# A binary convolution with group norm: the last affine piece moved behind the next packing, and the DMA queue ordered pair by pair

**Profiler page.** The page is one execution under the profiler, slowest core; times in us unless marked ns, Lnnn a source line. Parts: engine busy times, 40 slices in busy tenths (PEclk is TensorE's granted clock), DMA queues, the critical chain, the costliest instruction groups (busy, mean ns, idle before and its releaser), DMA issues.

```text
span 540.4 us, 6683 instructions
## 1 busy us (share of the span) xinstructions
PE 486.6 (90%) x2313; PEld 405.0 (75%) x2313; DVE 499.5 (92%) x533; ACT 460.1 (85%) x260; POOL 375.9 (70%) x338
## 2 busy tenths in 40 slices
PE   0049999999999999999999999999999999999993
PEld 0048778888787778878777888787778888887882
DVE  1467999999999999999999999999999999999775
ACT  5498989999999999999999999999899898989620
POOL 1145867877777788777777887777778767676990
PEclk9999999999999999999999999999999999999997
DMA  8999396899999999999999999999999999997556
GB/s 297 427 428 420 163 370 288 330 401 415 419 411 422 383 423 401 423 420 418 422 396 424 397 421 404 422 428 393 427 389 424 403 424 426 409 398 305 240 206 271
DMA packets 28400, 206.54 MB, mean 382 GB/s; under 512 B 3664, under 2 KB 3664, under 8 KB 20176
## 3 DMA queue, kind: packets, MB, share of 16 engines
q1 hardware_dynamic: 27792, 206.12, 93.7%
q10 hardware_dynamic: 576, 0.00, 0.1%
HBM read 103.35 MB, written 102.76 MB: 381 GB/s over the span
## 4 chain that ended last, share of the span: by engine, by line
DVE 72%; issue 11%; PE 9%; DVEq 1%; ACT 0%
DVE xt L464 23%; DVE tuples L426 20%; DVE xt L456 19%; DVE pk L448 8%; PE conv L354 8%; DVE group L441 1%; PE conv L363 1%; DVEq L67 1%; ACT bot L307 0%; DVEq L462 0%; DVEq L446 0%; DVE chan L432 0%; PE small L341 0%; DVEq L454 0%; DVEq L439 0%
## 5 line engine op out<-in xcount | busy, mean ns | idle before, releaser
L354 PE MATMUL conv<-pk,wT 128*128 128x448 f32 x2016 | 461.4, 382 | 21.3 <-DVE xt L456 13.1
L354 PEld LDWEIGHTS conv<-pk,wT 128*128 128x128 f32 x2016 | 377.3, 190 | 77.0 <-issue 32.3
L246 POOL TENSOR_SCALAR xt<-xt,xscale,xbias 128x1568 f32<-128x1568 f32 x128 | 224.5, 1772 | 3.3
L298 ACT ACTIVATE s<-xt,group 128x3136 fp8e4<-128x3136 f32 x64 | 182.9, 2904 | 40.4 <-DVE group L441 40.4
L464 DVE SCALAR_TENSOR_TENSOR xt<-bot,oscale,xt 128x1792 f32<-128x1792 f16 x64 | 144.6, 2259 | 0.0
L456 DVE SCALAR_TENSOR_TENSOR xt<-conv,oscale,xt 128x1792 f32<-128x1792 f32 x64 | 116.0, 1813 | 10.1 <-PE conv L363 10.1
L448 DVE SCALAR_TENSOR_TENSOR pk<-s 128x1568 fp32r<-128x1568 fp8e4 x64 | 115.8, 1811 | 4.2 <-ACT s L298 4.2
L426 DVE BATCH_NORM_STATS2 tuples<-xt 128x6 f32<-128x448 f32 x224 | 119.3, 598 | 0.0
L307 ACT ACTIVATE bot<-conv 128x1792 f16<-128x1792 f32 x64 | 93.3, 1458 | 19.5 <-PE conv L354 19.5
L286 ACT ACTIVATE junk<-xt 128x3136 fp8e4<-128x3136 f32 x32 | 90.2, 2819 | 7.1 <-DMA xt<-in_x_dram 4.8
L254 POOL TENSOR_TENSOR spread<-chan,place 128x24 f32<-128x24 f32 x32 | 7.6, 239 | 126.1 <-issue 106.1
(11 more groups left out here) (38 smaller groups left out, 33.5 us busy)
## 6 DMA issues: line engine op xcount, KB each, us to landing
xt<-in_x_dram SPq DMA_DIRECT2D x64, 1568.0 KB, 15.6
out_dram<-xt SPq DMA_DIRECT2D x64, 896.0 KB, 8.3
out_dram<-xt SPq DMA_DIRECT2D x64, 672.0 KB, 10.1
xt<-in_L_conv_weight_dram SPq DMA_DIRECT2D x1, 576.0 KB, 4.6
bn<-in_L_conv_gamma_dram ACTq DMA_DIRECT2D x1, 0.5 KB, 4.8
bn<-in_L_conv_beta_dram ACTq DMA_DIRECT2D x1, 0.5 KB, 9.1
bn<-in_L_conv_bn_mean_dram ACTq DMA_DIRECT2D x1, 0.5 KB, 12.5
bn<-in_L_conv_bn_var_dram ACTq DMA_DIRECT2D x1, 0.5 KB, 15.8
```

Source lines behind the costliest of these rows:

```text
L246: pool.tensor_scalar(part, part, xscale[:, h:h + 1], xbias[:, h:h + 1], ALU.mult, ALU.add)\
L298: act.activation(s[:, h, :, :].rearrange("c h w -> c (h w)"), xt[n % NB][:, h, :], ACT.Sign, saturate=False, scale=-1.0, bias=group[n % 2] ...
L354: last = pe.matmul(conv[:, c, 0:CHUNK], wT[:, t, :], pk[n % 2][:, c * ROWS + ky:(c + 1) * ROWS + ky, kx:kx + W], start=(t == 0), stop=(t = ...
```

**Old kernel.**

| what | value |
|---|---|
| time, median of 3 runs | 541.37 us (540.25 to 541.71) |
| profiled execution | 542.23 us, span 540.4 us |
| VectorE (DVE) busy | 499.5 us, 92% |
| TensorE (PE) matmul busy | 486.6 us, 90% |
| ScalarE (ACT) busy | 460.1 us, 85% |
| GpSimd (POOL) busy | 375.9 us, 70% |
| granted TensorE clock, mean | 0.995 |
| DMA moved | 206.54 MB, mean 382 GB/s |
| chain that ended last | DVE 72%, issue 11%, PE 9% |
| loads, 1,568 KB each | median 15.6 us from issue to landing |
| stores of 896 KB | median 8.3 us |
| stores of 672 KB | median 10.1 us |

**Task.**

```python
# x: (64, 128, 56, 56) f32; weight: (128, 128, 3, 3)
def _gn(v, G=32, eps=1e-5):            # group norm, 4 channels a group
    ...
    return ((g - m) / jnp.sqrt(s + eps)).reshape(v.shape)

def _L0_conv_ref(x, weight, gamma, beta, bn_mean, bn_var):
    residual = x
    out = binary_activation(x)          # sign(x) in the forward pass
    out = binary_conv3x3(out, weight)   # weights: mean(|w|) * sign(w)
    out = batchnorm_inference(out, gamma, beta, bn_mean, bn_var)
    return out + residual

x = x + _L0_conv_ref(_gn(x), ...)
```

**Change tried.** GpSimd waits, before the last of the four affine pieces of pair n, until VectorE has packed the first half of pair n + 1. SyncE's queue had two pairs in a turn, with the loads of two pairs behind the stores; now it has one pair in a turn: the last stores of pair n - 1, the two loads into the buffer that they free, and then the first stores of pair n.

```diff
-            for n in range(0, P + 2, 2):
-                for m in (n, n + 1):
-                    if there(m - 1):
-                        store_first(m - 1, 1)
-                        store_second(m - 1, 1)
-                    if there(m):
-                        store_first(m, 0)
-                        store_second(m, 0)
-                for m in (n + NB - 1, n + NB):
-                    if NB <= m < P:
-                        load(m, 0)
-                        load(m, 1)
+            for n in range(P + 1):
+                if there(n - 1):
+                    store_first(n - 1, 1)
+                    store_second(n - 1, 1)
+                if n >= 1 and there(n + NB - 1):
+                    load(n + NB - 1, 0)
+                    load(n + NB - 1, 1)
+                if there(n):
+                    store_first(n, 0)
+                    store_second(n, 0)
...
             def scale(n, h):
                 pool.wait_ge(signed, 2 * n + h + 1)
                 for q in range(JP):
+                    if h == 1 and q == JP - 1 and there(n + 1):
+
+                        pool.wait_ge(packed, PKN * (n + 1) + 1)
                     part = xt[n % NB][:, h, q * JN:(q + 1) * JN]
```

**Outcome.** Change in run time: +7.8%.

The change made the kernel slower: a median of 583.80 us (580.22 to 585.48, four runs) against 541.54 us before (540.25 to 541.95), a ratio of 1.0776 with a 95% interval of 1.0722 to 1.0829. The profiled execution after took 580.22 us, with a span of 578.5 us.

What follows compares the result with a forecast made beforehand. DMA was taken as the bound, allowing at most 0.7 us a pair; less 0.2 to 0.4 us of empty queue, about 0.35 remained. Over some 31 pairs that is 11 us, so 541.4 becomes 530.5 us, range 521 to 543.

Steps and rivals of the forecast that it cites:

- VectorE held up by GpSimd's fourth piece: VectorE's 1,344-element combination takes 2.54 us, 0.99 us of it held out of memory until GpSimd's last affine piece ends.
- What that gain is worth a pair: Of the 0.99 us freed on VectorE, DMA allows at most 0.7 us a pair; TensorE waits only 0.5 for VectorE.
- DMA's limit: DMA moves 6.42 MB a pair; at its best stretch of 433 GB/s that takes 14.8 us.
- The empty queue: In the new queue order, loads wait for stores just issued and hold back later stores: 0.2 to 0.4 us a pair.
- The way to the other side: Loads wait out an 8.3 us store, queue dry over a microsecond a pair: 15.8 us a pair, 549 us; slower 0.16.

**Why the prediction was wrong.**

**Main cause.** The new queue order makes each pair's loads wait for stores that were issued last, with nothing queued behind them. DMA's rate then falls in every turn: in one of the deepest dips from 421 to 161, 27, 217 and 213 GB/s in successive microseconds. With a second, shallower dip later in the turn, that holds the queue to 18 us a pair where the engines need 14.9. The kernel took 541.5 us before. With the new queue order alone, and GpSimd as before, it took 582.5 us; with both changes, 583.8; with both changes and the loads put behind two more stores, 530.9; with both changes and the loads waiting for stores one turn older, 523.9.

**VectorE held up by GpSimd's fourth piece: right, a little too large.** The prediction took 0.99 us of the 2.54 us combination as blocked time. After the change it took 1.61 or 1.81 us, so 0.73 to 0.93 us came back. The 1.81 us occur where the third piece still overlaps it: that piece, ending at 112.72 + 4.94 = 117.66 us, covers the first 0.4 us of the combination that starts at 117.26. The Trainium skill, page "SBUF — State Buffer", section "Who interferes with whom", says that a VectorE instruction with two SBUF inputs contends with a GpSimd instruction that reads SBUF, through a shared pair of ports held under an exclusive lock, while one with at most one SBUF input (outside the modes that use both ports) does not. The trace agrees on both: 2.54 against 1.61 us for the form that reads `bot` and `xt`, and unchanged 2.07 and 1.66 us where the form that reads PSUM ran beside the piece.

**What that gain is worth a pair: 0.68 us, about what was allowed.** The prediction let DMA cap the gain at 0.7 us a pair, and a pair went from 15.54 to 14.86 us. But what met it first was probably TensorE: with loads in time it was busy without a gap from 220 to 400 us, where it had waited 0.5 us a pair for VectorE before, and the pair stayed at 14.86 us whether the combination took 1.61 or 1.81. With the old queue, GpSimd's wait gave only 541.07 - 534.31 = 6.8 us, because that queue's loads came late once VectorE was faster (15.35 us a pair from 187 us on). With loads in time the same wait gave 541.07 - 523.90 = 17.2 us: 24 pairs at 14.86 us and 5 at 15.25 explain it, as 24 x 0.68 + 5 x 0.29 = 17.8.

**DMA's limit: nearly right.** The prediction took DMA's best stretch, 433 GB/s, and put 6.42 MB a pair at 14.8 us. The kernel with the older stores kept 426 GB/s in its middle, which makes 15.1 us. It ran at 14.86 us a pair all the same, on its reserve of loaded pairs: a load's median time to landing grew from 13.6 us (60 to 200 us) to 17.0 (240 to 300) and 20.7 (400 to 480), and the last pairs took 15.25.

**The empty queue: this is the step that failed.** The prediction gave the new order 0.2 to 0.4 us of empty queue a pair. The trace shows 3.0 us: the pair took 18.13 us, and 6.42 MB need 15.1 at 426 GB/s. About 1.8 us of it are lost where the loads are issued (2.5 for the loads issued at 279.4 us), and 1.1 in a second dip eight or nine microseconds later, which the prediction did not have. The estimate had no row behind it and did not follow what SyncE does once it is late. A late SyncE issues a whole turn at once: two loads and four stores within 4 us. The awaited stores are then the last of 6.4 MB, and both loads go out only near the end: in one turn at 279.4 and 281.0 us, when DMA had all but run out at about 278.4. Being late puts all stores at the tail, but it isn't needed for the loss: the first two turns took 17.75 and 18.29 us too, when SyncE still issued the awaited stores as VectorE finished them. The Trainium skill, page "DMA: Bandwidth & Descriptors", section "Anatomy of one DMA — SWDGE (gpsimd) path", gives about 2.0 us of fixed cost to a DMA issued by GpSimd, most of it the receipt of the last write, which must arrive before the semaphore rises. The first dip's 1.8 us a turn are of that size, for transfers issued by SyncE; no run here measures the receipt by itself.

**The way to the other side: right in kind, too mild.** The prediction named this very dry queue and gave 15.8 us a pair and 549 us. It took over a microsecond where 3 us were lost. It also read the 8.3 us to landing as a fixed time, and that row is the 896 KB store's. The awaited stores are the 672 KB ones, at 10.1 us before and 15.3 after: the same store takes longer with more queued ahead of it.

**When the loss began.** Six buffers of loaded pairs hid it: the loads came every 18 us from 61 us on, but VectorE kept 14.86 us a pair to 215 us. Up to the start of the last of the 29 pairs, the two traces differ by 11 x (14.86 - 15.54) = -7.5 us, 18 x (18.13 - 15.54) = +46.6 us, and a start 1.4 us earlier, together 37.7 us.

What stays open is the cause of the second dip. The kernel before has one too, once in two pairs (289 and 276 GB/s from 272 to 274 us); it is smaller, but there, with the loads behind two more stores, and gone only where the loads waited for older stores. No run separates its cause. The first dip is in part a late signal: a store reports its landing in 16 signals, and SyncE waits for all. Of the store that the first load waited for until 279.4 us, the trace has 15 by 277.7 us and the sixteenth at 279.4; in the next turn the last two came together. The gap ran from nothing to 1.8 us over the turns; why one comes late is not shown.

**What to carry to other kernels.**

Where one in-order queue holds both loads and stores, don't let a load wait for stores at the queue's tail. Put other transfers behind the awaited stores (1,792 KB of stores brought back 53 us here), or let the load wait for stores one turn older, even at the price of one buffer less of fetching ahead (60 us here). Look at both halves of a change apart: here a possible gain of 17 us and a loss of over 40 us lay in one diff. Judge DMA by GB/s in windows of one microsecond, and a queue by the distance between its issues in the first turns; the engines' waits show a shortage only when the buffers have run out.

**What the runs showed of the hardware that was not expected.**

Over the whole span the DMA share hardly moves when the rate dips in every turn: the queue of the loads and stores ("q1") held 93.7% of the engines' span before and 93.1% after, at 381 and 356 GB/s.

After the change TensorE stood idle from 276.94 to 279.20 us, waiting last for VectorE, which had waited for loads, and its granted clock in the microseconds after was 0.51, 0.50 and 0.50 (the 1.2 GHz level) before it rose again. Nine matmuls took 3.56 us there and 2.13 us at the full clock. It was a consequence of the late loads; with the loads in time the granted clock was 1.00 there. DMA, not TensorE, set the pace of those pairs.

GpSimd's `rstd` instruction, 0.69 us before, took 2.35 us when it started at 122.96 us, inside VectorE's combination of 122.69 to 124.76 us, which reads `bot` and `xt` and kept its 2.07 us. Before, it was `xscale` that fell there and took 2.07 us, against 0.19 or 0.20 now. So here it was GpSimd that was held up, and VectorE lost nothing.
